# Top-k search and last product of a transformer layer, reordered by tile

## The edit

- The search has four Newton steps with other constants; the first two counts look at half of the 1024 columns each. The factors of a tile's guesses are made by one operation (`plan`), and a Newton step is one operation on the way to the next count; a second one, for the step after, comes behind it.
- All 8 tiles of z are kept, and each engine's order is written out tile by tile, so that tiles in different counts follow each other on ScalarE.
- The normed x2 and b_out are added by TensorE into the bank of the last product, from the fp16 parts of x2 and a bf16 split of b_out (`begin_out`). GpSimd's gain and bias of x2 and VectorE's sum before the last layer norm are gone. The scale of the second weights moves into ScalarE's copy of the transposed hidden.
- ScalarE copies all of the transposed hidden, in two halves, and scales the last layer norm (`final_hat`), which GpSimd did; the last tile's stays with VectorE. The last two tiles' product is f32 like the others', not split into two fp16 parts.
- The compare for the second ternary weights moves from VectorE to GpSimd, and VectorE's part of them, in quarters, to an earlier place. The first two tiles of x2 are transposed one by one; VectorE's part in moving x2 goes to ScalarE. Most of the warming matmuls of this part are gone.

The core of the diff (what it takes out stands in the kernel before):

```diff
-NEWTON = (1.0, 0.8, 0.6, 0.4)
+NEWTON = (1.7, 0.887, 0.75, 0.39)
+COLUMNS = (slice(0, HID // 2), slice(HID // 2, HID), slice(0, HID), slice(0, HID), slice(0, HID))
+COUNTS = len(NEWTON) + 1
+WARM_FIRST = 10
 AIM = TOPK - 4.5
+GAPS = (HID // 2 - AIM, HID // 2 - AIM, HID - 2 * AIM, HID - 2 * AIM)
 START = 1.2816 / 0.3989 / HID
 STEP = 1.0 / 0.3989 / HID / (HID * 0.1755)
-WARM_FOUND = (10, 0, 12, 0)
+SLOPES = tuple(-0.5 * f * STEP for f in NEWTON)
+PLAN = (-START,) + SLOPES + (-START + SLOPES[0] * GAPS[0],) + tuple(s * g for s, g in zip(SLOPES[1:], GAPS[1:]))
 FLAT_ROUNDS = -(-TOPK // 8)
...
+            pool.wait_ge(tern_ready, 2)
+            pool.wait_ge(ld_fin, 16)
+            pool.tensor_scalar(minus, wfin[:, :, :].rearrange("p a n -> p (a n)"), nth[:, 1:2], 1.0, ALU.is_lt,
+                               ALU.mult).then_inc(tern_low, 1)
...
-            def x2_gain(t):
...
-                pool.tensor_tensor(xb2[:, t, :], xr[:, t, :], r("ln_gamma"), ALU.mult).then_inc(x2g_ready, 1)
-            def x2_bias(t):
-                pool.wait_ge(x2g_ready, t + 1)
-                pool.tensor_tensor(xb2[:, t, :], xb2[:, t, :], lnbo, ALU.add).then_inc(x2b_ready, 1)
...
+            def x2_split(t):
+                n = group_tokens(t)
+                pool.wait_ge(x2T_moved, KD * (group(t) + 1))
+                pool.tensor_scalar(x2h[:, :, n], x2f_at(t), 1.0, 1.0, ALU.mult, ALU.mult).then_inc(x2_hi, 1)
...
+            held_at = {}
+            def first_guess(t):
+                pool.wait_ge(z_relu, t + 1)
+                pool.tensor_scalar(plan[:, t, :], plan_c[:, :], zsum[:, t:t + 1], 1.0, ALU.mult,
+                                   ALU.mult).then_inc(guess[0], 1)
+            def newton(t, i):
+                n = len(NEWTON)
+                held = plan[:, t, 1 + n:2 + n] if i == 0 else ntb[:, t, i:i + 1]
+                if i > 0:
+                    pool.wait_ge(pool_step, held_at[i, t])
+                pool.wait_ge(counted[i], t + 1)
+                pool.tensor_scalar(nt[:, t, i + 1:i + 2], signs[:, t, i:i + 1], plan[:, t, 1 + i:2 + i], held,
+                                   ALU.mult, ALU.add).then_inc(guess[i + 1], 1)
+                pool.wait_ge(guess[i + 1], t + 1)
+                if i + 1 < n:
+                    pool.tensor_tensor(ntb[:, t, i + 1:i + 2], nt[:, t, i + 1:i + 2], plan[:, t, 2 + n + i:3 + n + i],
+                                       ALU.add).then_inc(pool_step, 1)
+                    steps["pool"] += 1
+                    held_at[i + 1, t] = steps["pool"]
                 else:
...
                     pool.tensor_scalar(tpos[:, t:t + 1], nt[:, t, i + 1:i + 2], -1.0, 0.0, ALU.mult,
...
+                                       ALU.add).then_inc(tpos_ready, 1)
             def final_rstd(t):
                 pool.wait_ge(x4_stats, t + 1)
                 rstd(rs2[:, t:t + 1], ve2[:, t:t + 1], mv2[:, t, 1:2], 1.0, 1e-5).then_inc(x4_rstd, 1)
...
+                if t < T - 1:
+                    pool.wait_ge(x4_rstd, t + 1)
+                    pool.tensor_scalar(ne2[:, t:t + 1], mv2[:, t, 0:1], rs2[:, t:t + 1], -1.0, ALU.mult,
+                                       ALU.mult).then_inc(x4_shift, 1)
...
+            first_guess(3)
+            newton(2, 1)
+            newton(1, 3)
+            newton(3, 0)
+            newton(2, 2)
+            shifted(3)
+            first_guess(4)
+            newton(3, 1)
+            newton(2, 3)
+            newton(4, 0)
+            newton(3, 2)
+            shifted(4)
+            first_guess(5)
+            newton(4, 1)
+            newton(3, 3)
+            newton(5, 0)
+            newton(4, 2)
...
+            newton(7, 1)
+            newton(6, 3)
+            final_rstd(2)
+            newton(7, 2)
+            final_gain(2)
+            final(2)
+            newton(7, 3)
+            final_rstd(3)
+            final_gain(3)
+            final(3)
+            final_rstd(4)
+            final_gain(4)
+            final(4)
+            final_rstd(5)
+            final_gain(5)
+            final(5)
+            final_rstd(6)
+            final_rstd(7)
+            final_gain(6)
+            final(6)
...
+                nc.scalar.activation(zp[:, t, :], pairs[t % 2][:, :], ACT.Relu,
                                      accum_out=zsum[:, t:t + 1]).then_inc(z_relu, 1)
...
+            def count(t, i):
+                at = plan[:, t, 0:1] if i == 0 else nt[:, t, i:i + 1]
                 act.wait_ge(guess[i], t + 1)
...
+                if len(counts) >= 8:
+                    act.wait_ge(*counts[-8])
                 counts.append((counted[i], t + 1))
...
+                nc.scalar.activation(junk[:, len(counts) % 8, COLUMNS[i]], zp[:, t, COLUMNS[i]], ACT.Sign, bias=at,
                                      accum_out=signs[:, t, i:i + 1]).then_inc(counted[i], 1)
...
+            def move_hT(t, part):
+                act.wait_ge(hT_ready, 2 * t + part + 1)
                 if t >= 2:
                     act.wait_ge(out_ready, t - 1)
...
+                half = slice(512 * part, 512 * part + 512)
+                nc.scalar.activation(hT[:, t % 2, half], hidden_banks(t)[:, half], ACT.Copy,
+                                     scale=sfin[:, 0:1]).then_inc(hT_act, 1)
+            def final_hat(t):
+                act.wait_ge(x4_shift, t + 1)
+                nc.scalar.activation(xh[:, t, :], out_bank(t), ACT.Identity, bias=ne2[:, t:t + 1],
+                                     scale=rs2[:, t:t + 1]).then_inc(x4_hat, 1)
...
+            count(3, 1)
+            count(2, 3)
+            move_hT(0, 0)
+            move_hT(0, 1)
+            count(4, 0)
+            count(3, 2)
+            move_hT(1, 0)
+            move_hT(1, 1)
+            count(2, 4)
+            relu(5)
+            count(4, 1)
+            count(3, 3)
+            count(5, 0)
+            count(4, 2)
+            count(3, 4)
+            relu(6)
...
+            count(7, 2)
+            move_hT(5, 0)
+            move_hT(5, 1)
+            count(6, 4)
+            final_hat(2)
+            count(7, 3)
+            count(7, 4)
+            final_hat(3)
+            move_hT(6, 0)
+            move_hT(6, 1)
+            move_hT(7, 0)
+            move_hT(7, 1)
+            final_hat(4)
+            final_hat(5)
+            final_hat(6)
...
+            quarter = [slice(n, n + HID // 2) for n in range(0, 2 * HID, HID // 2)]
+            ternary(wfin, tfin, 1, quarter[0])
             for t in range(T):
                 dve.wait_ge(f2_ready, t // TPB + 1)
                 dve.tensor_tensor(xr[:, t, :], bank(4 + t // TPB)[:, D * (t % TPB):D * (t % TPB) + D], scale2[:, :],
                                   ALU.mult).then_inc(f2_scaled, 1)
+            ternary(wfin, tfin, 1, quarter[1])
             dve.wait_ge(br4_ready, 1)
             dve.tensor_copy(br4, bank(1)[:, 0:D]).then_inc(br4_moved, 1)
+            ternary(wfin, tfin, 1, quarter[2])
             dve.wait_ge(br_ready, 1)
             dve.tensor_copy(brT[:, :, :].rearrange("p k n -> p (k n)"), bank(0)[:, 0:KD * B * BLK]).then_inc(br_moved, 1)
+            ternary(wfin, tfin, 1, quarter[3])
...
             def last_stats(t):
                 dve.wait_ge(out_ready, t + 1)
-                dve.wait_ge(x2b_ready, t + 1)
...
-                step(dve.scalar_tensor_tensor(out=x4[:, t % 2, :], in0=bank(6 + t % 2)[:, 0:D], scalar=sfin[:, 0:1],
-                                              in1=xb2[:, t, :], op0=ALU.mult, op1=ALU.add))
-                step(dve.bn_stats(st2[:, t, :], x4[:, t % 2, :]))
+                step(dve.bn_stats(st2[:, t, :], out_bank(t)))
                 dve.bn_aggr(mv2[:, t, :], st2[:, t, :]).then_inc(x4_stats, 1)
...
+            def last_final(t):
+                dve.wait_ge(x4_rstd, T)
+                step(dve.tensor_scalar(xh[:, t, :], out_bank(t), mv2[:, t, 0:1], rs2[:, t:t + 1], ALU.subtract, ALU.mult))
+                step(dve.tensor_tensor(fin_g[:, t, :], xh[:, t, :], r("gamma"), ALU.mult))
+                dve.wait_ge(x1b_ready, T)
+                dve.tensor_tensor(fin[:, t, :], fin_g[:, t, :], x1b[:, t, :], ALU.add).then_inc(fin_last, 1)
...
+            eight_below(4)
+            threshold(4)
+            last_stats(2)
+            eight_below(5)
+            threshold(5)
+            last_stats(3)
+            any_row(2)
+            keep(4)
+            keep(5)
...
             def sum_found(b):
...
-                keep_warm(WARM_FOUND[b], 7 if b < B - 1 else 0)
+                if b >= 1:
+                    pe.wait_ge(hT_act, 4 * b - 1)
                 pe.wait_ge(thresh_found, TPB * (b + 1))
                 for t in range(TPB * b, TPB * b + TPB):
...
+                    ins = nc.tensor.matmul(found_at, ones[:, 0:1], found[:, t:t + 1], start=(t % TPB == 0),
                                            stop=(t % TPB == TPB - 1))
                 ins.then_inc(found_sum, 1)
...
             def transpose_hidden(t):
                 pe.wait_ge(hid_ready, t + 1)
```

(210 more changed lines are left out.)

335 lines of the change are left out of this document (87 added, 248 removed).

## What the kernel has to compute

```python
# _L1_cond_ref, last lines
x = inputs + proj
out = (x - mu) / jnp.sqrt(var + EPS) * ln_gamma + ln_beta
...
# _L1_ffn_ref: x is that out, ternary_quant gives {-1, 0, 1} * mean(|W|)
z = x_flat @ ternary_quant(W_syn).T + b_syn
k = max(1, int(N * (1.0 - TARGET_SPARSITY)))      # N = 1024, k = 102
topv, _ = jax.lax.top_k(z, k)
thresh = topv[:, -1:]
hidden = jnp.where(z >= thresh, jax.nn.relu(z), 0.0)
out = hidden @ ternary_quant(W_out).T + b_out
return layernorm(x + out, gamma, beta)             # added to the first layer's x
```

## Baseline

| | us |
|---|---|
| median of 3 runs | 244.16 |
| lowest and highest | 242.34, 244.4 |
| the profiled execution's own time | 244.44 |
| span of its trace | 242.6 |
| busy: TensorE matmul (PE) | 196.8 |
| busy: VectorE (DVE) | 174.7 |
| busy: ScalarE (ACT) | 151.5 |
| busy: GpSimd (POOL) | 146.4 |

### Profiler output for the unedited kernel

How to read it: one execution, slowest core, us unless ns; L and a number is a source line. 1 busy time by engine, 2 the same in 40 slices (tenths; PEclk the granted TensorE clock), 3 DMA queues, 4 the chain that set the end, 5 groups by cost and what they waited for, 6 DMA issues and landing times.

```text
span 242.6 us, 3898 instructions
## 1 busy us (share of the span) xinstructions
PE 196.8 (81%) x1353; PEld 116.8 (48%) x1353; DVE 174.7 (72%) x333; ACT 151.5 (62%) x234; POOL 146.4 (60%) x264
## 2 busy tenths in 40 slices
PE   5979996978999989889888986976796991878750
PEld 2647664534545456323555633422373770765440
DVE  1478978797676667899973787939387967478853
ACT  3587778888686830694913047489859785783300
POOL 6129666383000075295055147998997998978985
PEclk9999999799999999999999999997999997699995
DMA  6999500000000000000000000000000000000011
GB/s 183 345 373 395 183 1 1 3 0 3 0 3 0 3 3 0 0 0 3 1 0 3 0 0 1 0 0 3 1 1 0 0 3 22 1 23 22 24 43 43
DMA packets 6676, 10.25 MB, mean 42 GB/s; under 512 B 640, under 2 KB 5504, under 8 KB 6528
## 3 DMA queue, kind: packets, MB, share of 16 engines
q1 hardware_dynamic: 6656, 9.99, 11.8%
HBM read 8.94 MB, written 1.05 MB: 41 GB/s over the span
## 4 chain that ended last, share of the span: by engine, by line
POOL 31%; PE 29%; DVE 17%; issue 10%; ACT 8%; DMA 3%; SPq 1%; POOLq 0%; ACTq 0%; DVEq 0%
POOL ne L549 9%; PE banks L1333 5%; DVE gmax L1039 4%; PE banks L1285 4%; DMA xs<-in_x 3%; PE banks L1317 3%; PE banks L1365 3%; POOL rs L429 3%; POOL xb L519 3%; PE banks L1301 3%; POOL nt L551 3%; POOL late L581 2%; DVE early L1058 2%; POOL xb L524 2%; POOL late L570 2%
## 5 line engine op out<-in xcount | busy, mean ns | idle before, releaser
L776 ACT ACTIVATE early<-vaug,nt 128x1024 bf16<-128x1024 f32 x40 | 45.8, 1146 | 16.1 <-POOL nt L551 9.0
L1254 PE MATMUL banks<-ident_h 128*128 128x512 f16 x157 | 39.9, 396 | 2.7 <-DVE ident_h L815 2.7
L671 ACT ACTIVATE probs<-banks,nbound 128x1024 f32<-128x1024 f32 x32 | 34.2, 1114 | 8.4 <-PE banks L1317 8.0
L1597 PE MATMUL banks<-wfin,probs 128*128 128x256 f32 x96 | 23.5, 401 | 4.8 <-ACT probs L784 4.8
L1254 PEld LDWEIGHTS banks<-ident_h 128*128 128x128 f16 x157 | 15.4, 103 | 19.1 <-issue 2.9
L549 POOL TENSOR_SCALAR ne<-signs,na,nb 128x1 f32<-128x1 f32 x32 | 22.5, 702 | 1.5 <-ACT early L776 1.4
L1597 PEld LDWEIGHTS banks<-wfin,probs 128*128 128x128 f32 x96 | 18.9, 202 | 8.0 <-issue 3.8
L1333 PE MATMUL banks<-probs,vaug 128*32 128x256 f32 x256 | 17.1, 385 | 0.2 <-ACT probs L671 0.2
L1285 PE MATMUL banks<-wqkv,xnT 128*128 128x512 f32 x32 | 15.5, 606 | 1.5 <-ACT xnT L637 1.5
L1143 DVE SCALAR_TENSOR_TENSOR w1s<-vaug,tpos 128x1024 f32<-128x1024 f32 x8 | 10.2, 1279 | 7.8 <-POOL tpos L556 7.8
L1317 PE MATMUL banks<-stacks 64*128 64x256 f16 x128 | 12.4, 274 | 3.5 <-DVE early L877 2.0
(11 more groups left out here) (214 smaller groups left out, 492.1 us busy)
## 6 DMA issues: line engine op xcount, KB each, us to landing
row<-in_rows SPq DMA_DIRECT2D x1, 1536.0 KB, 11.3
xs<-in_x SPq DMA_DIRECT2D x4, 256.0 KB, 7.5
w1s<-in_w SPq DMA_DIRECT2D x1, 1024.0 KB, 13.3
w2s<-in_w SPq DMA_DIRECT2D x1, 1024.0 KB, 9.8
wsyn<-in_wsyn_t SPq DMA_DIRECT2D x1, 1024.0 KB, 11.4
wfin<-in_wout_t SPq DMA_DIRECT2D x1, 1024.0 KB, 13.7
out_x<-late SPq DMA_DIRECT2D x8, 128.0 KB, 1.7
wqkv<-in_w_qkv SPq DMA_DIRECT2D x1, 768.0 KB, 7.0
```

The costliest lines, as they stand in the source:

```text
L671: nc.scalar.activation(probs[:, u % 4, :], pairs[u % 2][:, :], ACT.Exp, bias=nbound[:, 0:1], scale=DH ** -0.5 / QK_SCALE ** 2).then_inc(ex ...
L776: nc.scalar.activation(junk[len(counts) % 2], zp[:, t % 4, :], ACT.Sign, bias=nt[:, t, i:i + 1], accum_out=signs[:, t, i:i + 1]).then_inc( ...
L1254: nc.tensor.matmul(bank(bk), ident_h[:, :], ident_h[:, :].unsqueeze(1).broadcast_to([P, 4, P]), start=True, stop=True)
L1597: ins = nc.tensor.matmul(bank(6 + t % 2)[:, 0:D], hT[:, t % 2, P * f:P * f + P], tfin[:, f, :], start=(f == 0), stop=(f == FT - 1))
```

## Measured

Slower: a run takes 6.6% more time than it did.

The changed kernel takes 260.15 us (median of 4 runs, 256.54 to 261.18) against 243.25 us before, a ratio of 1.066 with a 95% interval of 1.055 to 1.078: slower by 6.6%, and outside the predicted range. The profiled execution took 256.54 us, the fastest of the four, with a span of 254.7 us at a mean granted clock of TensorE (a share of full speed) of 0.94; the others had spans of 257.5 to 258.6 us at 0.90 to 0.92. So the trace accounts for 12.1 us, where the medians are 16.9 apart. The longer executions all had the lower clock, but where their time went was not traced.

What follows compares the result with a forecast made beforehand. The prediction took a loop between ScalarE's counts and GpSimd's guesses to bound the kernel from the first relu on. It summed 2 + 7 - 1.5, about 7.5 us of gain, to 236.5 us, range 229 to 245.

Steps and rivals of the forecast that it cites:

- The first tile starts the stage some 2 us sooner: Start of the search: the first tile's own transpose starts the stage some 2 us sooner, counted as 2 us of gain.
- GpSimd's work falls and its guess no longer holds up ScalarE: Search: GpSimd loses about 2.3 us per tile and one of two dependent steps per guess; ScalarE idled 9.0 us for guesses.
- Half of the 16.1 us of idle comes back, 7 us: ScalarE, first relu to last count: half of its 16.1 us idle before counts comes back, 7 us of gain.
- The 2 to 3 us that the prediction allowed for a pair's transposes: Search: in the fixed order ScalarE waits for a pair's transposes behind keep, an estimated 2 to 3 us each.
- TensorE pays 1 to 2 us, for the f32 products of the last two tiles and the wait of tile 5: End: f32 products of 3.7 us replace the fp16 split, tile 5's waits for ScalarE; 1 to 2 us off the gain.
- It would end slower, at 249 us, with waits of 4 us for each pair and an end at a lower clock: Slower case, about 249 us: ScalarE waits 4 us or more per pair, and the end without warming matmuls runs slower-clocked.

## Afterwards

### Why the prediction was wrong

The main cause of the 6.6% is that the new order makes TensorE and ScalarE wait for each other, and that TensorE, with 85 warming matmuls in the whole kernel in place of 157, falls to half clock in those waits: ScalarE's copies wait 20.5 us for transposes, TensorE's products wait 3.4 and 2.4 us for ScalarE's scaling and then take 5.35 and 5.91 us in place of 3.67. With the new preparation taken off the way to the first relu the kernel still took 255.2 us, 4.8% over the kernel before. Warming matmuls in TensorE's waits brought that to 249.5 us, the flags of the last two pairs ahead of the products to 245.4, and the start's order and warmth to 242.5, the time of the kernel before. The rest, 1.8 of the 6.6 points, is the preparation. These shares belong to this sequence of steps. The last of these kernels has 163 warming matmuls, about as many as the kernel before. That one has a stretch at a lower clock too (0.67 from 200 to 210 us) and was not run with more of them, so what its order would gain by them stays open.

- *The first tile starts the stage some 2 us sooner.* Wrong, the step with the largest error: the first relu came 7.5 us later (152.22 against 144.73 us). The sum had no term for the work that the diff puts ahead of the search, and its compare on GpSimd ran beside VectorE's `key_dir` (a tile of the key weights times a row, summed), which took 4.44 us in place of 0.42, and TensorE waited 5.6 us for what follows, with a granted clock of 0.66 behind that wait. With the compare back on VectorE the kernel took 254.8 us; the kernel before with that compare alone moved to GpSimd took 248.8 us in place of 244.9. The gain itself didn't show either: with the preparation off the way the first relu came 31.3 us after the start of `key_dir`, before the change 31.5.
- *GpSimd's work falls and its guess no longer holds up ScalarE.* Right: GpSimd's busy time fell from 146.4 to 129.6 us, and ScalarE's waits before counts from 16.1 to 0.8 us.
- *Half of the 16.1 us of idle comes back, 7 us.* Wrong: ScalarE's waits between the first relu and the last count were 18.0 us before and 17.5 after, and that stretch grew from 73.4 to 73.8 us. The 2 to 3 us that the prediction allowed for a pair's transposes held for the first two pairs (2.3 and 2.2 us), but it was 5.9 for the third and 10.0 for the last, where the kernel before waited 7.5, and 6.2 us of waits for the transposes of x2 were not seen. With the flag ahead of the second product in the last two pairs the third wait, 7.4 us in the kernel with warming matmuls, fell to 2.7 us and the time by 4.0 us, from 249.5 to 245.4.
- *TensorE pays 1 to 2 us, for the f32 products of the last two tiles and the wait of tile 5.* The mechanism was right, the size too small. From the start of the last count to the end it is 28.7 us, before 24.5. The last two f32 products took 3.67 us each, as priced, 7.5 us with the gap between them; the fp16 ones that they replace took 3.7 for both tiles, so this alone costs 3.9 us. Ahead of them the products of tiles 2 and 4 waited 3.4 and 2.4 us, as a bank is freed only by ScalarE's final scaling, where VectorE's statistics freed it before, and then took 5.35 and 5.91 us; the prediction had that wait for tile 5 alone, and every f32 product at full clock.
- *It would end slower, at 249 us, with waits of 4 us for each pair and an end at a lower clock.* Half right: the clock did fall, already in the search (0.73 from 200 to 210 us, 0.54 from 220 to 230), and the last two pairs waited over 4 us, the first two not; but the sentence left out the start, and so its time was 11 us too low.

A gain at one point alone was taken back at the next stretch at half clock. With all preparation off the way, the first relu came again 31.3 us after the start of `key_dir` in place of 38.5, and the time was the same as with the compare alone put back (255.2 and 254.8 us): the clock was 0.50 from 160 to 170 us, and the products of tiles 2, 4 and 6 took 6.34, 6.42 and 5.60 us. On top of the compare put back, a new order of the start alone and of the end alone gave 0.7 and 1.2 us, inside their uncertainty.

### What to carry to other kernels

When work is taken off the engine that ends the waits, write down for each in-order engine what it will wait for next: a fixed order only moves the wait where a new dependency (here bank, then product, then flag, then transpose) crosses two engines. Price a matmul behind a wait at the clock that rows behind such a wait show, and keep warming matmuls in the waits that a reorder opens. Work that looks free because its engine is idle must also be checked for what runs beside it, and for the chain that it is put in front of.

### What the runs showed of the hardware

- GpSimd's compare of 128x2048 f32 took 7.19 us in both kernels that had it; VectorE did it in 1.28 us. A VectorE operation with two operands in SBUF, the on-chip memory of the engines, that began 0.4 us into it took 4.44 us in place of 0.42, and a multiply of 128x512 that began 1.1 us before its end took 1.37 in place of 0.48. The Trainium skill, page "SBUF — State Buffer", section "Who interferes with whom", says that a VectorE instruction with two SBUF inputs contends with a GpSimd instruction that reads SBUF. The trace agrees. The Trainium skill says in the same section, of VectorE's two-port modes, that whoever issues first has the shared ports for its whole instruction. `key_dir` was not held that long: it was over 2.3 us before the compare ended by the profile (118.14 and 120.46 us), and a second one like it took 0.43 us while the compare still ran. Spans on GpSimd are rough in the profile, so the runs don't settle how long the compare held it.
- Matmuls whose result is thrown away, 64 of them in the waits of the last three pairs, made the kernel 5.7 us faster (255.2 to 249.5 us): the f32 products behind the waits fell from 6.34 and 6.42 to 3.67 us. The granted clock from 210 to 220 us was 0.55, most of the stretch at the lower of its two levels (1.2 and 2.4 GHz), and 1.00 with them. The Trainium skill, page "TensorE: Matmul & The Clock Gate", section "What's actually happening", calls the throttled state the default that activity releases. These runs agree: more activity, on useless matmuls, gave the higher clock.
